# First layer of the first router in three passes of fp16 halves, with the tokens split from PSUM and the weights split at the head of the stage

**Profiler page.** How to read it: one execution, slowest core, us unless ns; L and a number is a source line. 1 busy time by engine, 2 the same in 40 slices (tenths; PEclk the granted TensorE clock), 3 DMA queues, 4 the chain that set the end, 5 groups by cost and what they waited for, 6 DMA issues and landing times.

```text
span 993.0 us, 17715 instructions
## 1 busy us (share of the span) xinstructions
PE 814.1 (82%) x5862; PEld 484.2 (49%) x5862; DVE 662.0 (67%) x1965; ACT 618.5 (62%) x915; POOL 633.8 (64%) x414
## 2 busy tenths in 40 slices
PE   1989456657999649558677679999999999999997
PEld 0335112224444227422222256777777777777776
DVE  4428999993566458487579676766666666666564
ACT  1653333321444447348677648888989898989895
POOL 4003999830266727647469876777777777767685
PEclk9989788996999869969779898999999999999999
DMA  5689400007200030052600000000000000000000
GB/s 134 101 114 180 129 0 0 12 8 177 76 25 7 5 89 30 29 173 54 181 10 0 1 0 2 3 11 0 11 0 11 0 11 0 11 0 11 0 12 13
DMA packets 52693, 40.41 MB, mean 41 GB/s; under 512 B 5995, under 2 KB 44638, under 8 KB 52638
## 3 DMA queue, kind: packets, MB, share of 16 engines
q1 hardware_dynamic: 49566, 37.27, 16.7%
q0 software_dynamic: 3072, 2.51, 0.9%
HBM read 18.05 MB, written 14.88 MB: 33 GB/s over the span
## 4 chain that ended last, share of the span: by engine, by line
PE 54%; DVE 10%; issue 4%; ACT 3%; DMA 3%; POOL 2%; SPq 0%; DVEq 0%; POOLq 0%; ACTq 0%
PE PS L1617 52%; DVE scratch L1409 2%; DVE resid L1346 2%; POOL disp L587 2%; PE PS L1624 2%; DMA A<-in_L_ffn_w 1%; DVE scratch L1417 1%; DVE stats L1195 1%; ACT scratch L833 1%; ACT scratch L782 0%; DVE scratch L1366 0%; DMA A<-disp 0%; DVE scratch L1198 0%; DVE scratch L1373 0%; PE PS L2001 0%
## 5 line engine op out<-in xcount | busy, mean ns | idle before, releaser
L673 POOL TENSOR_TENSOR scratch<-scratch 128x1024 f16<-128x1024 f32 x128 | 272.7, 2133 | 105.1 <-ACT scratch L1039 102.2
L1570 DVE SCALAR_TENSOR_TENSOR resid<-PS,coef,resid 128x128 f32<-128x128 f32 x512 | 144.2, 345 | 135.8 <-PE PS L1617 134.0
L1617 PEld LDWEIGHTS PS<-A,scratch 128*128 128x128 f16 x3456 | 204.2, 98 | 33.9 <-DVE A L1313 2.0
L1617 PE MATMUL PS<-A,scratch 128*128 128x128 f16 x3456 | 217.0, 219 | 1.8 <-DVE scratch L1309 1.0
L1617 PE MATMUL PS<-A 128*128 (+1 forms) x768 | 188.4, 382 | 0.0
L1035 ACT ACTIVATE scratch<-PS,cols 128x512 f32<-128x512 f32 x256 | 164.0, 684 | 15.2 <-PE PS L1617 14.7
L1617 PE MATMUL PS<-scratch,ident 128*128 128x512 f32 x176 | 98.5, 686 | 55.1 <-DVE scratch L1166 52.3
L1039 ACT ACTIVATE scratch<-scratch 128x1024 f16<-128x1024 f32 x128 | 135.3, 1057 | 5.2
L550 POOL TENSOR_TENSOR scratch<-A 128x1024 f32<-128x1024 f32 x32 | 76.7, 2408 | 88.8 <-DVE A L1142 75.6
L1617 PEld LDWEIGHTS PS<-A 128*128 128x128 f16 x768 | 72.4, 99 | 72.1 <-issue 10.7
L587 POOL DMA_INDIRECT disp<-A,scratch x64 | 65.3, 1021 | 48.6 <-DVE scratch L1254 31.0
(11 more groups left out here) (283 smaller groups left out, 1309.6 us busy)
## 6 DMA issues: line engine op xcount, KB each, us to landing
A<-A SPq DMA_DIRECT2D x22, 256.0 KB, 5.6
y_rows<-zeros SPq DMA_DIRECT2D x8, 512.0 KB, 6.2
A<-y_rows SPq DMA_DIRECT2D x16, 256.0 KB, 3.5
disp<-zeros SPq DMA_DIRECT2D x4, 528.0 KB, 20.0
A<-disp SPq DMA_DIRECT2D x4, 528.0 KB, 6.0
resid<-in_L_attn_x SPq DMA_DIRECT2D x8, 256.0 KB, 4.9
A<-scratch SPq DMA_DIRECT2D x8, 256.0 KB, 4.4
A<-in_L_ffn_ew SPq DMA_DIRECT2D x1, 2048.0 KB, 12.4
```

The lines of the kernel that those rows point to most:

```text
L673: pool.tensor_tensor(h_low[n % 4], h_full[n % 2], h_high[n % 4], SUB).then_inc(S("m1_low"), 1)
L1570: last = STT(out=resid[:, g, :], in0=bank(4 + e % 2)[:, t * C:(t + 1) * C], scalar=coef[:, t, e:e + 1], in1=resid[:, g, :], op0=MUL, op1=ADD)
L1617: return nc.tensor.matmul(o, l, r, start=start, stop=stop)
```

**Starting point.**

- measured time, median of 3 (lowest, highest): 994.95 us (994.43, 997.31)
- profiled execution: time, span: 994.82 us, 993.0 us
- busy: PE, DVE, ACT, POOL: 814.1, 662.0, 618.5, 633.8 us
- granted TensorE clock, 252 to 322 us: 1.00
- PE busy in 299.0 to 310.5 us (about one batch): 10.98 us
- DVE, ACT, POOL busy in the same stretch: 7.45, 5.17, 7.83 us
- start of the second layer (`router_logits_T`), one batch and the next: 298.05, 309.58 us
- the experts' fp16 matmuls (the group of 3,456): mean of one: 219 ns

**Task.**

```python
x = x + _L0_attn_ref(_layernorm(x), ...)            # 8 x 512 tokens, 128 channels
xn = _layernorm(x)
logits = relu(xn @ rw1 + rb1) @ rw2 + rb2           # rw1 128x512, rw2 512x8
vals, ids = top_k(logits, 2)
pos = cumsum(one_hot(ids), axis=0) - 1              # place of each token in its expert's list
disp[ids, clip(pos)] += xn * (pos < CAP)            # rows scattered to the experts
```

**Change tried.** The first layer (`router_hidden`) multiplies three pairs of fp16 halves (high by high, high by low, low by high) into one bank where it did one fp32 matmul for each head. ScalarE's copy of the transposed tokens now writes the high half, and a new VectorE operation, `xT5_low`, subtracts it from the bank to make the low half; TensorE waits for that one. In VectorE's order it stands between `gate_o(b+2)` and `route(b)`. The weights are scaled by 1,024 and split once at the start of stage 5, and the relu scales back. Two ScalarE signals in stage 1 are dropped, and the waits on them take the next later signal of the same engine. `E0_SPLITS` shifts the counts of the experts' split signals by one.

```diff
--- before.py
+++ after.py
...
@@ -274,6 +274,8 @@
             return kk_home[kk_at[i, m]]
 
         yg5, sq5 = halves(0), halves(6)
+        x5_hl = [v.bitcast(f16).rearrange("p (s t) -> p s t", s=2) for v in halves(1)]
+        r1_hl = carve(7)[:, 0:512].bitcast(f16).rearrange("p (s n) -> p s n", s=2)
         o_std = [carve(7)[:, 512 + NT * u:512 + NT * u + NT] for u in range(2)]
         x_mv = carve(7)[:, 520:520 + 2 * TILES].rearrange("p (n s) -> p n s", s=2)
         x_rstd = carve(7)[:, 584:584 + TILES]
@@ -349,6 +351,7 @@
         hid_hl = [carve(2 * u + 2, 2).bitcast(f16).rearrange("p (s i t) -> p s i t", s=2, i=4) for u in range(2)]
         e0_hl1 = A2[:, :].bitcast(f16).rearrange("p (e s n) -> p e s n", e=E0, s=2)
         e0_hl2 = A3[:, :].bitcast(f16).rearrange("p (e s n) -> p e s n", e=E0, s=2)
+        E0_SPLITS = 1
         PARTS = ((0, 0), (0, 1), (1, 0))
 
         r7 = carve(7)[:, 688:688 + 2 * TILES].rearrange("p (s n) -> p s n", s=2)
@@ -419,11 +422,11 @@
                 rows_b = slice(H * b, H * b + H)
                 sp.wait_ge(S("k_copied"), at(b))
                 sp.dma_start(kR[rows_b], kS[:, b, :]).then_inc(s_kin, 16)
-                sp.wait_ge(S("beta"), at(b))
+                sp.wait_ge(S("sgm1"), at(b))
                 sp.dma_start(beta[rows_b, :], bS[0:H, b, :]).then_inc(s_bin, 16)
                 sp.wait_ge(S("v_copied"), at(b))
                 sp.dma_start(vR[rows_b], vS[:, b, :]).then_inc(s_vin, 16)
-            sp.wait_ge(S("q_copied"), at(B - 1))
+            sp.wait_ge(S("k_copied"), at(B - 1))
             for b in range(B):
                 sp.dma_start(qR[H * b:H * b + H], qS[:, b, :]).then_inc(s_qin, 16)
 
@@ -455,7 +458,7 @@
                 sp.dma_start(xd[:, bts(k, 2 * NT), :], dv[:, bts(k, 2 * NT), :]).then_inc(s_disp[k], 16)
 
             sp.wait_ge(s_eo, 16 * E0 * NT)
-            sp.wait_ge(S("e0_low"), at(7))
+            sp.wait_ge(S("split_low"), at(E0_SPLITS + 7))
             yv = y_rows.rearrange("(k n p) c -> k p n c", k=TOP0, p=128)
             for b in range(B):
                 if b >= 2:
@@ -702,11 +705,11 @@
                 if not last:
                     xT_copy(b + 1, 1 - u)
                 act.wait_ge(S("proj_q"), at(b))
-                A_(A7[:, c], bank(2), ACT.Copy).then_inc(S("q_copied"), 1)
+                A_(A7[:, c], bank(2), ACT.Copy)
                 act.wait_ge(S("proj_k"), at(b))
                 A_(A6[:, c], bank(3), ACT.Copy).then_inc(S("k_copied"), 1)
                 act.wait_ge(S("proj_b"), at(b))
-                A_(carve(7, 4)[0:H, c], bank(6)[0:H, :], ACT.Sigmoid).then_inc(S("beta"), 1)
+                A_(carve(7, 4)[0:H, c], bank(6)[0:H, :], ACT.Sigmoid)
                 act.wait_ge(S("proj_g"), at(b))
                 act.wait_ge(S("sg_1"), at(b, 2))
                 A_(sgm[u], bank(5), ACT.Sigmoid).then_inc(S("sgm1"), 1)
@@ -752,6 +755,8 @@
                     A_(bank(n % 2), kk_pair(a, m)[:, max(i, j) % 2, :], ACT.Identity, scale=-1.0, bias=1.0).then_inc(S("r0_decay"), 1)
             stage_end(act, 3)
 
+            A_(r1_hl[:, 0, :], w_r1[:, :], ACT.Copy, scale=SCALE).then_inc(S("split_high"), 1)
+
             def square_o(b):
                 act.wait_ge(S("centred"), at(b))
                 act.wait_ge(S("o_var"), at(b, 2))
@@ -770,7 +775,7 @@
                 u = b % 2
                 act.wait_ge(S("transposed"), B + at(b))
                 act.wait_ge(S("hid5_mm"), at(b * HC0 + HC0 - 1, 2 * HC0))
-                A_(xT[u], bank(1), ACT.Copy).then_inc(S("xT_copied"), 1)
+                A_(x5_hl[u][:, 0, :], bank(1), ACT.Copy).then_inc(S("xT_copied"), 1)
                 r = rows5[RING_OF[b]]
                 act.wait_ge(S("ids5"), at(b))
                 A_(r[:, 1, :, 0:C], r[:, 0, :, 0:C], ACT.Copy).then_inc(S("rows5"), 1)
@@ -779,7 +784,7 @@
                 n = b * HC0 + h
                 act.wait_ge(S("lgT5_mm"), at(b, 2))
                 act.wait_ge(S("hid5_mm"), at(n))
-                A_(hid[b % 2][:, h, :], bank(HID5[n % 2]), ACT.Relu,
+                A_(hid[b % 2][:, h, :], bank(HID5[n % 2]), ACT.Relu, scale=1.0 / SCALE,
                    bias=cols[:, RB1 + h:RB1 + h + 1]).then_inc(S("hid5"), 1)
 
             def lgT5_copy(b):
@@ -808,7 +813,7 @@
             def weights0_high(k):
                 hl, w = ((e0_hl1, e0w1), (e0_hl2, e0w2.rearrange("p e i c -> p e (i c)")))[k // 4]
                 two = slice(2 * (k % 4), 2 * (k % 4) + 2)
-                A_(hl[:, two, 0, :], w[:, two, :], ACT.Copy, scale=SCALE).then_inc(S("e0_high"), 1)
+                A_(hl[:, two, 0, :], w[:, two, :], ACT.Copy, scale=SCALE).then_inc(S("split_high"), 1)
 
             act.wait_ge(s_diff, 1)
             A_(tmpb[:, :], tmpa[:, :], ACT.Exp).then_inc(s_exp, 1)
@@ -1220,6 +1225,10 @@
                     last = TS(rows5[RING_OF[b]][:, 0, t, 0:C], resid[:, g, :], x_mv[:, g, 0:1], x_rstd[:, g:g + 1], SUB, MUL)
                 last.then_inc(S("xn"), 1)
 
+            def xT5_low(b):
+                dve.wait_ge(S("xT_copied"), B + at(b))
+                TT(x5_hl[b % 2][:, 1, :], bank(1), x5_hl[b % 2][:, 0, :], SUB).then_inc(S("xT_low"), 1)
+
             def route(b, u):
 
                 dve.wait_ge(S("lg5_mm"), at(b))
@@ -1253,11 +1262,14 @@
                 V.tensor_copy(slot[:, :, bts(b, NT)], row)
                 TT(slot_to[:, :, bts(b, NT)], row, over_cap, ADD).then_inc(S("slots"), 1)
 
+            dve.wait_ge(S("split_high"), at(E0_SPLITS - 1))
+            STT(out=r1_hl[:, 1, :], in0=w_r1[:, :], scalar=SCALE, in1=r1_hl[:, 0, :], op0=MUL, op1=SUB).then_inc(S("split_low"), 1)
             V.memset(carry, 0.0)
             gate_o(0)
             gate_o(1)
             add_o(0)
             normalise5(0)
+            xT5_low(0)
             add_o(1)
             for b in range(B):
                 if b:
@@ -1266,6 +1278,8 @@
                     normalise5(b + 1)
                 if b + 2 < B:
                     gate_o(b + 2)
+                if b + 1 < B:
+                    xT5_low(b + 1)
                 route(b, b % 2)
                 if b + 2 < B:
                     add_o(b + 2)
@@ -1277,9 +1291,9 @@
             def weights0_low(k):
                 hl, w = ((e0_hl1, e0w1), (e0_hl2, e0w2.rearrange("p e i c -> p e (i c)")))[k // 4]
                 two = slice(2 * (k % 4), 2 * (k % 4) + 2)
-                dve.wait_ge(S("e0_high"), at(k))
+                dve.wait_ge(S("split_high"), at(E0_SPLITS + k))
                 STT(out=hl[:, two, 1, :], in0=w[:, two, :], scalar=SCALE, in1=hl[:, two, 0, :],
-                    op0=MUL, op1=SUB).then_inc(S("e0_low"), 1)
+                    op0=MUL, op1=SUB).then_inc(S("split_low"), 1)
 
             TT(pick2, pickg[:, 0], pickg[:, 1], ADD)
             for k in range(6):
@@ -1646,8 +1660,8 @@
                 if not last:
                     transpose_ahead(b + 1, 1 - u, "xn", "xT_copied", "transposed")
                 pe.wait_ge(S("xT_copied"), at(b))
-                for n, w, free, done in ((2, w_q, "q_copied", "proj_q"), (3, w_k, "k_copied", "proj_k"),
-                                         (6, w_b, "beta", "proj_b"), (5, w_g, "sg_1", "proj_g"),
+                for n, w, free, done in ((2, w_q, "k_copied", "proj_q"), (3, w_k, "k_copied", "proj_k"),
+                                         (6, w_b, "sgm1", "proj_b"), (5, w_g, "sg_1", "proj_g"),
                                          (4, w_v, "v_copied", "proj_v")):
                     pe.wait_ge(S(free), at(b, 1))
                     mm(bank(n)[0:H, :] if w is w_b else bank(n), w[:, :], xT[u]).then_inc(S(done), 1)
@@ -1715,7 +1729,7 @@
 
             def transpose5(b):
                 pe.wait_ge(S("xn"), B + at(b))
-                pe.wait_ge(S("xT_copied"), B + at(b, 1))
+                pe.wait_ge(S("xT_low"), at(b, 1))
                 transposes(bank(1), rows5[RING_OF[b]][:, 0, :, 0:C]).then_inc(S("transposed"), 1)
 
             def count_picks(b, u):
@@ -1732,11 +1746,15 @@
                 last.then_inc(S("counts"), 1)
 
             def router_hidden(b, heads):
-                pe.wait_ge(S("xT_copied"), B + at(b))
+                pe.wait_ge(S("xT_low"), at(b))
+                pe.wait_ge(S("split_low"), at(E0_SPLITS - 1))
                 for h in heads:
                     n = b * HC0 + h
                     pe.wait_ge(S("hid5"), at(n, 2))
-                    mm(bank(HID5[n % 2]), tile(w_r1, h), xT[b % 2]).then_inc(S("hid5_mm"), 1)
+                    for k, (sw, sx) in enumerate(PARTS):
+                        last = mm(bank(HID5[n % 2]), tile(r1_hl[:, sw, :], h), x5_hl[b % 2][:, sx, :],
+                                  start=k == 0, stop=k == len(PARTS) - 1)
+                    last.then_inc(S("hid5_mm"), 1)
 
             def router_logits_T(b):
                 pe.wait_ge(S("hid5"), at(b * HC0 + HC0 - 1))
@@ -1790,7 +1808,7 @@
 
             def hidden0(e):
                 pe.wait_ge(S("xdT"), at(e))
-                pe.wait_ge(S("e0_low"), at(e // 2))
```

(11 more changed lines are left out.)

**Predicted.** It took the loop through VectorE's route and statistics, ScalarE's square root and relus, and the second layer as the bound, not TensorE. Six routes (1.4 us) less perhaps 0.3 made 994.95 + 1.1 = 996.1 us, range 994.2 to 998.2.

**Outcome.** Run time stayed within half a per cent, up by 0.33%.

The changed kernel took 998.7 us (median of 23 runs, 997.25 to 1000.79), the kernel before 995.4 us in the same comparison (994.43 to 997.59). The ratio is 1.0033, 95% interval 1.0026 to 1.0040: 3.3 us slower.

A forecast was written before the change was run, and what follows sets the result against it.

The forecast's parts named there:

- the forecast of 1.1 us: Router stage: six routes 0.23 us later each make 1.4 us, first batch gives back perhaps 0.3 us; 996.1 us in all.
- TensorE is busy, but is not what paces the router stage: Router stage: TensorE busy 10.98 of 11.53 us, yet the repeating loop avoids the first layer; saved time becomes almost all idle.
- The six passes: First layer, two heads: six fp16 passes at 219 ns take 1.31 us for 1.88, saving about 1.1 us a batch.
- The subtraction stands in that loop: VectorE, ahead of route: xT5_low ends at about 303.61, so route starts about 0.23 us later in each of six batches.
- The dropped signals and the split of the weights cost nothing: Stage 1 signals and weight split: both lie in idle time, so they add nothing.
- The first batch: First batch of the router stage: the split adds 0.7 us; shorter passes give about that back, perhaps 0.3 us more.
- The step that failed: From router stage to kernel end: the stage's added 1.1 us goes straight onto the total, 994.95 to 996.1 us.

The follow-up runs named there:

- only the side parts: Kernel before with two stage 1 signals dropped and the weights split at the head of stage 5, first layer still fp32: 995.67 us against 995.28, ratio 1.0002.

**Why the forecast of 1.1 us was too small.**

**TensorE is busy, but is not what paces the router stage: right.** The forecast said that the batches are paced by a loop through VectorE's routing and statistics, ScalarE's square root and last two relus, and the second layer, and that shorter passes would turn into idle time. They did: two heads took 1.46 us for 1.88, and TensorE's wait before the second layer grew from 0.52 to 1.31 us. (The six passes were forecast at 1.31 us, so a batch saves 0.84 us of TensorE's work and not 1.1; it changes nothing in the sum.) With the three fp16 passes in and the subtraction left out, the kernel took 995.61 us against 995.28.

**The subtraction stands in that loop: right, but smaller than forecast.** It was priced at 0.23 us a batch (the forecast's own figures, 302.87, 0.05 and 0.69, give 303.61 and so 0.21) and measured 0.1: the period went from 11.52 to 11.60 us. The copy ahead of it and its duration of 0.69 us came as forecast; routing started 0.60 us after its start, ahead of its end, where the forecast had waited the whole 0.69. In this trace the duration of the subtraction overlaps the next VectorE operation's, so sums should be made of starts.

**The dropped signals and the split of the weights cost nothing: right.** Alone they made 995.67 us against 995.28, ratio 1.0002.

**The first batch: nearly even, as forecast.** The forecast set the split at 0.7 us and let the shorter passes give back that and 0.3 us more. The split costs 0.7 us, by the fp32 kernel with the subtraction alone (38.16 us from the end of stage 3 to the first scatter, 37.46 with only the side parts). With the shorter passes as well it is 36.98 us: at the lower clock they give 1.2 us back, so the batch gains 0.5 us. In these three executions the clock rises equally far, 22.5 us, behind the end of stage 3.

**The step that failed: what is added to the path is what the kernel loses.** The forecast summed the delay of the router stage, 1.1 us, took everything behind it to shift by as much, and so put the cost of the stages behind at nothing. Yet TensorE's clock is at its lower level, 1.2 GHz, when each of them begins, and rises some microseconds later. The main cause of the 3.3 us is that in layer 0's experts this rise comes one step, 3.4 us, later, and nothing behind it wins that back: 116.05 us after the rise in the router stage in the kernel before, 119.47 us in the changed one (8.6 us after the experts' first transposes instead of 6.0). From it to the last rise both take 235.5 us, and from there to the end 391.4 and 391.3 us. The delay on the path itself was not larger than forecast but smaller: the first batch gained 0.5 us, the next five lost 0.6.

Two things carry this. First, a bare delay ahead of the experts in the otherwise unchanged kernel does the same: 1.18, 2.36 and 3.50 us cost 3.7, 3.4 and 4.3 us by the medians, and with 1.18 us three of twelve times stayed at 994.4 to 995.1 us and nine lay at 998.4 us and more, with none between. Second, in eleven profiled executions, of the two kernels and the nine variants that were run, the rise in the experts comes 116.05 or 119.47 us after the one in the router stage, and the last rise 351.6 or 355.0 us after it, nothing else. The later ones go with a start of the experts 110.89 us or more behind the rise in the router stage; up to 110.66 us it is the earlier. In its own profile the unchanged kernel lay at 110.06 us, in three more executions, with an added delay taken off, at 110.06, 110.35 and 110.89: within a microsecond of the step, and at its edge in one.

The rises do not follow the program's own start: the one in the router stage lay between 250.0 and 253.0 us in these executions, kernels of both kinds mixed, and always 225.3 us behind the trace's first record of the upper level. Those 2.9 us are most of the spread within the times of one kernel, 3.2 us before and 3.5 us after. The Trainium skill, "TensorE: Matmul & The Clock Gate", Part 1, says of what decides on the clock that it is "free-running — it doesn't reset when your kernel starts". The traces agree with that: the first record lies at 24.8 to 27.7 us, anywhere between, while the distances from there take fixed values. The same part says that the loss from such ramps is under 1% of a typical span; here one step was 0.34%, inside that, and three times the forecast.

**What stays open.** Why the changed kernel takes the step in nearly every execution is not shown. The one trace of it has the step, and its times say the same (the lowest, 997.25 us, is above the median of the kernel before by 1.9 us, and 16 of 23 are at 998 us or more, none of 90 of the unchanged kernel). But compared at an equal place of the clock's rise, the change added nothing to the start of the experts (133.38 us from the end of stage 3, against 133.41 and 133.48 without it), and how much it adds at another place has no trace. The subtraction alone, in the fp32 kernel, added 1.6 us and took the step in 6 of 6 executions; without the subtraction it was 1 of 12. With the subtraction in the first batch only, 0.7 us on the path, it was 3 of 11. Delays ahead of the rise in the router stage and behind it may count differently; no run tells that apart.

**What to carry to other kernels.**

When a stage ends and the next begins with TensorE at the lower clock, price a delay ahead of it as a range and not as its length: the time moves in steps, here 3.3 to 4.3 us at the median with bare delays and the change alike, and a kernel that lies just ahead of a step can pay a whole one for about a microsecond. To learn how near it lies, put a bare delay of known length ahead of that stage in the unchanged kernel and compare the single times, and not only the medians, at two or three lengths; and compare traces from one rise of the granted clock to the next, to find the first distance that changed. One profile of each kernel is too few to measure a delay of half a microsecond. Work taken from a busy engine is worth little until the loop of waits runs through it, so follow which wait ends last before the busy share.

**What the runs showed of the hardware that was not expected.**

- In eleven executions of eleven kernels the rise of TensorE's clock in the router stage came 225.3 us after the trace's first record of the upper level, the rise in layer 0's experts 116.05 or 119.47 us after that, the last rise 235.5 us after that, several stages on, and the end 391.2 to 391.5 us after the last rise. So the span of an execution is where the first record falls (24.8 to 27.7 us) plus one of two sums.
- Delays of 1.18, 2.36 and 3.50 us cost 3.7, 3.4 and 4.3 us at the median, and the share of executions at 998 us or more was 9 of 12, 10 of 11 and 6 of 7.
- A VectorE subtraction of 512 columns out of PSUM that lasts 0.69 us let the next operation start 0.60 us after its own start (305.86, 306.46).
- Single kernels fall in two groups of times some 4 us apart, with nothing in between (three of twelve at 995 us, nine from 998.4 us with the delay of 1.18 us), so that a median tells mostly which group is the larger.
- The same first batch of stage 5 took 36.82 to 38.11 us in four executions, depending on where the clock's rise fell in it.
- The last scatters of the stage took 1.97 us in place of 0.97, two or three of them, and the stage's end moved by 0.6 us with their number.
